# An attention and expert kernel with its expert hand-over reordered: result scaling on ScalarE, first slots planned from eleven blocks

## The chip, the core and the metric

The kernel runs on one core of a Trainium2 chip. The metric is device time in microseconds (us), median of three runs. The engines are TensorE (PE), VectorE (DVE), ScalarE (ACT), GpSimd (POOL) and SyncE (SP, which here only issues DMAs). Each works through its own instructions in order; semaphores tie them together.

## What is computed

Input are 3327 rows of 128 features, padded to 26 tiles of 128 rows (13 blocks of 256), and an adjacency matrix. A graph attention step comes first, then a transformer block with 4 query heads of 32 and 8 experts, of which each row takes two:

```python
x = x + _L0_gnn_ref(_layernorm(x), adj, Wq, Wk)      # cosine attention under adj
h = _rmsnorm(_layernorm(x), ln1_w)                    # q, k, v, rope, causal softmax
x2 = x + y @ wo.T
flat = _rmsnorm(x2, ln2_w)
probs = softmax(flat @ router_w.T)                    # top 2 of 8, weights normalised
for e in range(NE):
    hh = silu(flat @ w1[e].T) * (flat @ w3[e].T)
    out = out + weights[:, e:e + 1] * (hh @ w2[e].T)
```

## The kernel before

The graph step runs until about 340 us and is not touched. Three stages of the rest matter.

**Causal attention** (353 to 773 us). Query block i of 256 rows meets `slots(i)` = 2(i + 1) key tiles, so there are 182 tiles, numbered n = i(i + 1) + k by `tile_number`. For each tile TensorE makes the values (L1598) and the sums (L1609) from the exponentials of this tile, then the scores two tiles ahead (L1580). ScalarE makes the exponentials (L799). Each block's row maxima must be known before its scores. For them TensorE makes "fills": a fill is the scores of 128 queries and two heads against one key block (L1543), in one of three PSUM banks (`row_bank`), and VectorE reduces it (`row_max`, L1086). There are 364 fills. `fills_issued(n)` says how many are issued ahead of tile n; the blocks below AHEAD are filled before tile 0. When a block's last fill is out, VectorE takes its maximum (L1094), TensorE turns that (L1560, `maxima`), and VectorE writes the negated maxima into Qs (L1103, `negated_max`), on which the block's first scores wait. The fills go up by 2.4 a tile and end at tile 141.

**Routing along.** GROUPS collects blocks: 0 to 5, 6 to 8, 9 and 10, 11, and 12, the last (`LATER`). A group's routing is strung along the attention tiles after it: VectorE and TensorE alternate, a block's rows are turned (L1641) and routed (L1654), then VectorE picks the two experts (`first_choice`, `second_choice`), makes the shares and the slots (`slots_of`), and GpSimd scatters the rows to `slot_rows` in HBM (L612), sorted by expert. `early_plan` (L1283 to L1295) counts the full tiles of 256 slots per expert after 12 blocks, at tile COUNTED = 174, and gives the first 12 of the 33 slot tiles. SP may load those once the rows of 12 blocks are scattered.

**Experts** (from 773 us). For slot tile s TensorE turns the rows (`turn_slots`, L1752), makes the hidden products (`hidden_rows`, L1768: 18 multiplications) and the output (`expert_out`, L1781: 18 more). ScalarE copies the turned slots (L849), makes SiLU (L854) and rounds the gated product to its high half (L859); VectorE gates (L1377), makes the low half (L1382) and scales the result by the share (L1390, `scaled_result`), and GpSimd scatters it to `slot_outs` (L646). TensorE runs `hidden_rows(s + 2)` and `turn_slots(s + 4)` ahead of `expert_out(s)`. `hidden_rows` needs two PSUM halves of three banks each, so it waits for the gate of the tile two before; `expert_out` waits for the low half, and for the scaling of the tile before (`y_scaled`). The last block's routing lies among the first expert tiles. ScalarE must change its function table for a root or an exponential and again for SiLU (`load_table`, L732). At the end SP loads both results of every row (eight DMAs, L507), VectorE adds them (L1418, L1419) and SP stores.

## Time and profile before

| | us |
|---|---|
| runs, median (lowest to highest) | 931.97 (930.56 to 933.83) |
| profiled execution, own time | 931.4 |
| its span | 929.6 |
| busy in it: TensorE | 812.1 (87%) |
| VectorE | 708.1 (76%) |
| ScalarE | 552.9 (59%) |
| GpSimd | 262.2 (28%) |

All durations below come from that one execution. A busy share is a mean over stages with different limits: the timeline of a stretch says more. A timeline row gives start, duration, engine, line, operation, and in brackets the idle time before it and what ended that. Several instructions of a kind stand in one row with "x" and their number. TensorE's instructions overlap, and their ends are modelled, so distances between starts are better than durations.

### The profile page before, as it was taken

What the parts mean: (1) busy time and instruction counts of PE and PEld (TensorE: products, weight loads), DVE (VectorE), ACT (ScalarE), POOL (GpSimd) and SP (SyncE); (2) the same over time, 40 slices, a digit from 0 to 9 for tenths busy, and PEclk for the clock granted to TensorE, in tenths of its full rate; (3) what the DMA queues carried; (4) which work ended last, traced back from release to release, by engine and by line L of the source; (5) the groups of instructions that cost most, each with busy time, mean ns of one, the idle gap of its engine ahead of it and who ended that gap; (6) DMA issues with size and microseconds to landing.
All of it is one profiled execution on the core that took longest, in us unless ns stands there. A gap on an engine that the chain in (4) does not pass through costs nothing.

```text
span 929.6 us, 22459 instructions
## 1 busy us (share of the span) xinstructions
PE 812.1 (87%) x8297; PEld 551.8 (59%) x8297; DVE 708.1 (76%) x1517; ACT 552.9 (59%) x869; POOL 262.2 (28%) x300
## 2 busy tenths in 40 slices
PE   3679999999998877999988899998999987699980
PEld 2458888888886753545445444453454335588870
DVE  5879999999998458888776877868775234777763
ACT  3668888888887652546655344534456765466650
...
GB/s 320 138 2 148 158 243 191 149 216 227 148 188 128 41 80 200 154 152 150 149 106 1 1 28 39 7 2 24 14 1 1 26 10 50 47 76 63 77 49 220
DMA packets 57637, 93.51 MB, mean 101 GB/s; under 512 B 4749, under 2 KB 49001, under 8 KB 53691
## 3 DMA queue, kind: packets, MB, share of 16 engines
...
## 4 chain that ended last, share of the span: by engine, by line
PE 47%; DVE 29%; issue 14%; ACT 4%; POOL 4%; DMA 1%; SPq 0%; DVEq 0%; POOLq 0%; ACTq 0%
PE ps L1598 9%; PE ps L1580 9%; DVE cm L1086 7%; PE ps L1609 7%; PE ps L1768 6%; DVE U L981 6%; PE ps L1543 6%; DVE tmp L974 5%; PE ps L1781 3%; PE ps L1468 1%; POOL tmp L541 1%; POOL half_bytes L545 1%; PE ps L1624 1%; DVE half_bytes L950 1%; POOL slot_outs L646 1%
## 5 line engine op out<-in xcount | busy, mean ns | idle before, releaser
L799 ACT ACTIVATE tmp<-ps 128x1024 f32<-128x1024 f32 (+1 forms) x182 | 179.9, 992 | 188.6 <-PE ps L1580 159.6
L1086 DVE TENSOR_REDUCE cm<-ps 128x2 f32<-128x512 f32 (+1 forms) x364 | 222.0, 663 | 68.9 <-PE ps L1543 57.0
L1468 PE MATMUL ps<-half_bytes 128*128 128x256 f16 x1014 | 140.1, 276 | 1.4 <-DVE half_bytes L950 1.4
L1481 PE MATMUL ps<-Qs,U 128*128 128x257 f16 x676 | 131.8, 275 | 4.5 <-DVE U L981 2.8
L1483 PE MATMUL ps<-Qs,U 128*128 128x129 f16 x676 | 122.6, 221 | 0.0
L1598 PE MATMUL ps<-tmp,V 128*32 128x256 f32 (+1 forms) x1456 | 114.9, 387 | 8.2 <-ACT tmp L799 4.4
L720 ACT ACTIVATE tmp<-ps 128x512 f32<-128x512 f32 x169 | 100.9, 597 | 33.5 <-PE ps L1468 32.7
L974 DVE SCALAR_TENSOR_TENSOR tmp<-adj_bytes,tmp 128x512 f32<-128x512 int32 x169 | 115.4, 683 | 3.4 <-ACT tmp L720 2.8
L1543 PE MATMUL ps<-Ks,Qs 128*128 128x256 f16 (+1 forms) x728 | 109.9, 272 | 8.7 <-DVE cm L1086 5.3
L1580 PE MATMUL ps<-Qs,Ks 128*128 128x512 f16 (+1 forms) x364 | 111.5, 380 | 5.8 <-DVE U L1121 4.4
L981 DVE TENSOR_TENSOR U<-tmp,U 128x512 f16<-128x512 f32 x169 | 115.3, 682 | 0.1
L1609 PE MATMUL ps<-tmp,tab 128*32 128x256 f32 (+1 forms) x1456 | 111.1, 375 | 0.0
L725 ACT ACTIVATE U<-tmp 128x512 f16<-128x512 f32 x169 | 105.6, 625 | 6.8 <-DVE tmp L974 4.6
L1468 PEld LDWEIGHTS ps<-half_bytes 128*128 128x128 f16 x1014 | 93.5, 99 | 12.8 <-DVE half_bytes L950 1.8
L1543 PEld LDWEIGHTS ps<-Ks,Qs 128*128 128x128 f16 x728 | 69.0, 99 | 52.4 <-DVE cm L1086 14.3
L541 POOL TENSOR_TENSOR tmp<-tmp 128x512 f32<-128x512 f32 x13 | 16.5, 1267 | 253.5 <-DVE tmp L1067 253.5
L646 POOL DMA_INDIRECT slot_outs<-Qs x66 | 77.4, 1173 | 36.5 <-issue 18.3
L1481 PEld LDWEIGHTS ps<-Qs,U 128*128 128x128 f16 x676 | 66.1, 98 | 22.9 <-DVE U L981 14.6
L1768 PE MATMUL ps<-Qs,adj_bytes 128*128 128x256 f16 x594 | 72.5, 277 | 3.6 <-DVE tmp L1377 1.2
L612 POOL DMA_INDIRECT slot_rows<-adj_bytes,slot_of x52 | 51.0, 980 | 70.1 <-DVEq L1244 55.9
L1580 PEld LDWEIGHTS ps<-Qs,Ks 128*128 128x128 f16 x364 | 23.8, 98 | 76.2 <-issue 46.2
L1483 PEld LDWEIGHTS ps<-Qs,U 128*128 128x128 f16 x676 | 66.3, 98 | 1.3
(182 smaller groups left out, 1072.8 us busy)
## 6 DMA issues: line engine op xcount, KB each, us to landing
...
slot_outs<-Qs POOLq DMA_INDIRECT x66, 2.7
...
```

What stands on the lines that cost most here:

```text
L799: act.activation(dst, pair, ACT.Exp, scale=SCALE).then_inc(e_ready, 1)
L974: dve.scalar_tensor_tensor(out=Em[m % 3], in0=adj2[:, i % 2, 2 * p:2 * p + 2, :].rearrange("p t c -> p (t c)"), scalar=0.0, in1=Eg[m % 2], ...
L981: dve.tensor_tensor(Gl[m % GRING], Em[m % 3], Gh[m % GRING], ALU.subtract).then_inc(g_low, 1)
L1086: dve.tensor_reduce(cm[:, t, 2 * g:2 * g + 2, j:j + 1].rearrange("p h j -> p (h j)"), row_bank(a_seen)[:, 0:2 * keys].rearrange("p (h k) - ...
L1468: ins = pe.matmul(ps[:, m % GRING, w * BT:(w + 1) * BT], qa[:, 0, jt * P:(jt + 1) * P], ka[:, 1, i * BT:(i + 1) * BT], start=(k == 0), sto ...
L1481: pe.matmul(bank[:, 0:HW16], Gh[m % GRING][:, at:at + P], H16[:, 2 * j + w, :], start=(j == 0 and w == 0), stop=False, skip_group_check=True)
L1483: ins = pe.matmul(bank[:, 0:C + 1], Gl[m % GRING][:, at:at + P], H16[:, 2 * j + w, 0:C + 1], start=False, stop=(j == NB - 1 and w == 1), s ...
L1543: ins = pe.matmul(bank[:, h * keys:(h + 1) * keys], Qs[:, b, 2 * g + h, t * P:(t + 1) * P], Ks[:, g, j * BT:j * BT + keys], start=h == 0 o ...
L1580: ins = pe.matmul(out_, Ks[:, g, j * BT + u * P:j * BT + (u + 1) * P], Qs[:, i, 2 * g:2 * g + 2, q0:BT], start=True, stop=k >= 2)
L1598: ins = pe.matmul(ps[HD * h:HD * h + HD, 6, q0:BT], V[:, 2 * j + u, h // 2, :], E[n % EBUF][:, h * w:(h + 1) * w], start=k == 0, stop=k == ...
L1609: ins = pe.matmul(ps[HD * h:HD * h + HD, 6, BT + q0:2 * BT], ones[:, 0:HD], E[n % EBUF][:, h * w:(h + 1) * w], start=False, stop=k == slot ...
L1768: ins = pe.matmul(dst, wa[:, bass.ds(expert[s], 1), c * P:(c + 1) * P] .rearrange("p a c -> p (a c)"), fa, start=(q == 0), stop=(q == len( ...
```

## The change

The fills follow a new schedule: only blocks 0 and 1 are filled before tile 0, and each later block's fills are spread evenly up to three tiles (two for block 2) before its first tile, so that they end at tile 152. `early_plan` moves from tile 174 to tile 152 and counts 11 blocks in place of 12; SP waits for the rows of 11. Slot tiles 0 and 1 are turned inside attention, at tiles 176 and 178. `scaled_result` moves from VectorE to ScalarE for all 33 expert tiles. The last block's routing is put in another order among the expert tiles and uses PSUM bank 7, the plan is split over two tiles (`slot_plan`, `later_plan`), and ScalarE changes tables behind tiles 1 and 2. GpSimd scatters results 0 to 2 before it prepares the last block's rows. At the end ScalarE's queue issues four of the eight loads.

```diff
         def fills_issued(n):
 
-            return min(fills_up_to(NB), fills_up_to(AHEAD) + 12 * n // 5)
+            n0, f0 = 0, fills_up_to(AHEAD)
+            for b in range(AHEAD, NB):
+                n1, f1 = tile_number(b, 0) - (2 if b == AHEAD else 3), fills_up_to(b + 1)
+                if n <= n1:
+                    return f0 - (f0 - f1) * (n - n0) // (n1 - n0)
+                n0, f0 = n1, f1
+            return f0
...
-        AHEAD = 3
+        AHEAD = 2
...
-        COUNTED = group_start(LATER - 1) + chosen_at(LATER - 1) + 5
+        COUNTED = group_start(LATER - 2) + chosen_at(LATER - 2) + 5
+        COUNTED_TO = GROUPS[LATER - 2][1]
+        TURNED_AHEAD = [tile_number(LAST, slots(LAST) - 6), tile_number(LAST, slots(LAST) - 4)]
 
         def last_rows():
             return ps[:, 6, :]
+
+        def last_route():
+            return ps[:, 7, :]
...
-            sp.wait_ge(scattered, 16 * 4 * LAST)
+            sp.wait_ge(scattered, 16 * 4 * COUNTED_TO)
...
-                for k in range(2):
-                    sp.dma_start(Yk[k][:, t0:t1, :],
-                                 slot_outs[k * TP:(k + 1) * TP, :].rearrange("(p t) c -> p t c", p=P)[:, t0:t1, :]
-                                 ).then_inc(yk_in[c], 16)
+                sp.dma_start(Yk[0][:, t0:t1, :],
+                             slot_outs[0:TP, :].rearrange("(p t) c -> p t c", p=P)[:, t0:t1, :]).then_inc(yk_in[c], 16)
...
             place_rows(LATER)
+            scatter_results(0)
+            scatter_results(1)
+            scatter_results(2)
             f_scaled(LATER, LAST)
             f_halves(LATER, LAST)
             x_add(LATER, LAST)
-            scatter_results(0)
-            scatter_results(1)
+            scatter_results(3)
             for t in range(2 * LAST, NT):
                 scatter_rows(LATER, t)
-            for s in range(2, SLOT_TILES):
+            for s in range(4, SLOT_TILES):
...
+            def scaled_result(s):
+                k = s % RESULTS
+                act.wait_ge(y_done, s + 1)
+                if s >= RESULTS:
+                    act.wait_ge(y_out[k], 32 * (s // RESULTS))
+                for t in range(2):
+                    ins = act.activation(Y[k][:, t, :], slot_result(s)[:, t * C:(t + 1) * C], ACT.Copy,
+                                         scale=Sf[:, s % SLOTS_AHEAD, t, C + 1:C + 2])
+                ins.then_inc(y_scaled, 1)
...
+                    if n in TURNED_AHEAD:
+                        slots_turned(TURNED_AHEAD.index(n))
...
-            load_table(ACT.Sqrt)
-            roots(XR + 3 + LATER, 1, 2 * GROUPS[LATER][0], NT)
-            load_table(ACT.Exp)
-            likely(LATER)
-            load_table(ACT.Silu)
             for s in range(SLOT_TILES):
                 if s + 2 < SLOT_TILES:
                     silu(s + 2)
                 if s + 4 < SLOT_TILES:
                     slots_turned(s + 4)
+                scaled_result(s)
                 if s + 2 < SLOT_TILES:
                     gated_highs(s + 2)
+                if s == 1:
+                    load_table(ACT.Sqrt)
+                    roots(XR + 3 + LATER, 1, 2 * GROUPS[LATER][0], NT)
+                    load_table(ACT.Silu)
+                if s == 2:
+                    load_table(ACT.Exp)
+                    likely(LATER)
+                    load_table(ACT.Silu)
+            for k in range(RESULTS):
+                act.wait_ge(y_out[k], 32 * len(range(k, SLOT_TILES, RESULTS)))
+            for c, (t0, t1) in enumerate(FINAL):
+                act.dma_start(Yk[1][:, t0:t1, :],
+                              slot_outs[TP:2 * TP, :].rearrange("(p t) c -> p t c", p=P)[:, t0:t1, :]).then_inc(yk_in[c], 16)
...
-                dve.sem_inc(slots_ready, 1)
+                if g < LATER:
+                    dve.sem_inc(slots_ready, 1)
...
-            add_output(LAST)
-            out_moments(LAST)
-            mean_squares(LATER)
...
             gate(0)
             gated_rest(0)
+            add_output(LAST)
+            gate(1)
             weighted_turn(LAST)
-            gate(1)
-            keep_logits(LAST)
-            first_choice(LATER)
             gated_rest(1)
-            inverse_roots(LATER)
-            scaled_logits(LATER)
-            second_choice(LATER)
             for s in range(SLOT_TILES):
                 if s + 2 < SLOT_TILES:
                     gate(s + 2)
-                scaled_result(s)
+                if s == 0:
+                    keep_logits(LAST)
+                    first_choice(LATER)
+                if s == 1:
+                    second_choice(LATER)
                 if s + 2 < SLOT_TILES:
                     gated_rest(s + 2)
                 if s == 0:
-                    shares(LATER)
-                if s == 1:
+                    out_moments(LAST)
+                    mean_squares(LATER)
+                if s == 2:
+                    inverse_roots(LATER)
+                    scaled_logits(LATER)
                     slots_of(LATER)
                     plan_counts()
-                if s == 2:
+                if s == 3:
+                    shares(LATER)
+                    dve.sem_inc(slots_ready, 1)
+                if s == 4:
                     slot_plan()
+                if s == 5:
+                    later_plan()
...
+                if b == LAST:
+                    pe.wait_ge(ft_done, 5)
+                bank = row_bank(a_filled) if b < LAST else last_route()
                 for t in range(2):
...
+                if g == LATER:
+                    pe.wait_ge(ft_done, 7)
+                bank = (row_bank(a_filled) if g < LATER else last_route())[:, 0:n * NE].rearrange("p (t e) -> p t e", e=NE)
                 pe.matmul(bank, before16, chosen[:, t0:t1, :], start=True, stop=False, skip_group_check=True)
...
+                    if n in TURNED_AHEAD:
+                        turn_slots(TURNED_AHEAD.index(n))
...
-            turn_slots(0)
-            turn_slots(1)
             hidden_rows(0)
-            through_wo(LAST)
             turn_slots(2)
             hidden_rows(1)
+            turn_slots(3)
+            through_wo(LAST)
+            hidden_rows(2)
             turn_rows(LAST)
-            turn_slots(3)
-            hidden_rows(2)
-            route(LAST)
+            turn_slots(4)
+            pe.wait_ge(rows_read, a_filled)
             for s in range(SLOT_TILES):
                 if 3 <= s + 2 < SLOT_TILES:
                     hidden_rows(s + 2)
-                if s + 4 < SLOT_TILES:
+                if 5 <= s + 4 < SLOT_TILES:
                     turn_slots(s + 4)
+                expert_out(s)
+                if s == 0:
+                    route(LAST)
                 if s == 2:
-                    pe.wait_ge(y_scaled, 2)
                     ranks(LATER)
                     all_counts()
-                expert_out(s)
```

`later_plan` is the second half of the old `slot_plan` (`plan_tiles` and what follows); `early_plan` has COUNTED_TO for LAST, `early_counts` waits for one group less, and `turn_slots`, now also called within attention, waits for `rows_read`. Line numbers of the changed kernel lie 31 to 33 higher on TensorE and DVE.

On TensorE, around the early plan. Before, a row of counts (L1682) stands among plain attention tiles, of which each is values, sums and scores (three rows):

```order
2505 L1598 MATMUL ps<-tmp,V 32x256 x4
2506 L1609 MATMUL ps<-tmp,tab 32x256 x4
2507 L1580 MATMUL ps<-Qs,Ks 128x512 x2
2508 L1682 MATMUL ps<-chosen_sum,tab 128x8
2509 L1598 MATMUL ps<-tmp,V 32x256 x4
```

In the changed kernel fills (L1574) stand just ahead of it, and block 12's maxima (L1591) right behind. The scores of L1611 and L1614 (the causal mask) are block 12's first:

```order
2441 L1574 MATMUL ps<-Ks,Qs 128x256 x4
2442 L1629 MATMUL ps<-tmp,V 32x256 x4
2443 L1640 MATMUL ps<-tmp,tab 32x256 x4
2444 L1611 MATMUL ps<-Qs,Ks 128x512 x2
2445 L1717 MATMUL ps<-chosen_sum,tab 128x8
2446 L1591 MATMUL ps<-tab,m 4x128 x2
...
2452 L1611 MATMUL ps<-Qs,Ks 128x512
2453 L1614 MATMUL ps<-tab 128x2x128
```

The counts have moved 22 tiles up, to between the last fills and the last block's maxima. On VectorE the same place in the changed kernel has the plan between the last reductions of fills and the negated maxima (L1132); before, nothing but reductions stood there:

```order
1059 L1115 TENSOR_REDUCE cm<-ps 128x2 x2
1060 L1123 TENSOR_REDUCE m<-cm 128x8
...
1064 L1313 TENSOR_TENSOR counts<-ps,tab 1x88
...
1092 L1326 TENSOR_TENSOR used<-counts 1x8
...
1094 L1132 TENSOR_TENSOR Qs<-ps,tab 4x4x128 x2
```

So fourteen small instructions of the plan now stand ahead of the negated maxima in VectorE's queue.

On ScalarE, in the first expert tiles before (L854 SiLU, L849 slots, L859 high half, L665 root, L825 exponential):

```order
593 L854 ACTIVATE tmp<-ps 128x768
594 L849 ACTIVATE Qs<-ps 128x512
595 L859 ACTIVATE H<-tmp 128x768
596 L732 ACT_TABLE_LOAD
597 L732 ACTIVATE unused<-bias 128x1
598 L665 ACTIVATE stat<-stat,bias 128x2
599 L732 ACT_TABLE_LOAD
600 L732 ACTIVATE unused<-bias 128x1
601 L825 ACTIVATE H<-H 128x16
602 L732 ACT_TABLE_LOAD
```

and in the changed kernel (L846 SiLU, L841 slots, L858 scaling, L851 high half), from tile 3's SiLU on:

```order
603 L846 ACTIVATE tmp<-ps 128x768
604 L841 ACTIVATE Qs<-ps 128x512
605 L858 ACTIVATE Qs<-ps,Qs 128x128 x2
606 L851 ACTIVATE H<-tmp 128x768
607 L743 ACT_TABLE_LOAD
608 L743 ACTIVATE unused<-bias 128x1
609 L676 ACTIVATE stat<-stat,bias 128x2
610 L743 ACT_TABLE_LOAD
611 L743 ACTIVATE unused<-bias 128x1
612 L846 ACTIVATE tmp<-ps 128x768
```

The three loads in a row have become two pairs with a whole tile's work between them (the second pair stands behind the next L851), and each tile has two scalings more.

## Rows read from the trace of the kernel before

**Rows 1.** Timeline: first values of attention tiles, and one stretch of three fills.

```profile
598.55 0.64 PE L1598 MATMUL ps<-tmp,V 128*32 128x256 f32 x8
...
600.75 0.64 PE L1598 MATMUL ps<-tmp,V 128*32 128x256 f32 x8
...
601.13 1.88 DVE L1086 TENSOR_REDUCE cm<-ps 128x2 f32<-128x512 f32 x3
...
612.63 0.64 PE L1598 MATMUL ps<-tmp,V 128*32 128x256 f32 x8 [0.15 <-PE ps L1641]
...
616.06 0.64 PE L1598 MATMUL ps<-tmp,V 128*32 128x256 f32 x8
...
618.48 0.64 PE L1598 MATMUL ps<-tmp,V 128*32 128x256 f32 x8
...
621.02 0.64 PE L1598 MATMUL ps<-tmp,V 128*32 128x256 f32 x8
...
756.58 0.64 PE L1598 MATMUL ps<-tmp,V 128*32 128x256 f32 x8
...
758.12 0.64 PE L1598 MATMUL ps<-tmp,V 128*32 128x256 f32 x8
```

**Rows 2.** Timeline of TensorE: last sums of attention, and hidden product 7.

```profile
772.13 0.61 PE L1609 MATMUL ps<-tmp,tab 128*32 128x256 f32 x8
...
813.40 1.87 PE L1768 MATMUL ps<-Qs,adj_bytes 128*128 128x256 f16 x15
```

**Rows 3.** Busy time in the rhythm: stretch, its length, each engine, clock, DMA.

```profile
core 0: us, PE busy (x) PEld busy (x) DVE busy (x) ACT busy (x) POOL busy (x), PEclk, DMA share, GB/s
...
844.00:890.00 46.00, 45.28 (x537) 39.83 (x534) 32.91 (x55) 28.91 (x41) 32.11 (x28) 1.00 0.25 69
```

**Rows 4.** Timeline of the end: first and last load, last additions.

```profile
913.24 0.34 SPq L507 DMA_DIRECT2D X<-slot_outs  x1
...
916.80 0.44 SPq L507 DMA_DIRECT2D Ks<-slot_outs  x1
...
924.89 0.96 DVE L1418 TENSOR_TENSOR U<-U,X 128x768 f32<-128x768 f32 x1 [0.20 <-DMA Ks<-slot_outs]
```

**Rows 5.** Busy time around the first tile; columns as in rows 3.

```profile
353.00:362.40 9.40, 5.94 (x35) 2.71 (x32) 8.51 (x16) 1.21 (x3) 0.00 (x0) 0.86 0.44 103
362.40:387.60 25.20, 24.57 (x271) 12.93 (x271) 20.66 (x38) 11.91 (x16) 1.45 (x2) 0.95 1.04 221
```

**Rows 6.** Busy time: choices and shares, slots, early plan. Timeline: negated maxima.

```profile
712.90:717.95 5.05, 5.05 (x70) 1.86 (x62) 4.31 (x22) 3.06 (x5) 0.73 (x1) 1.00 0.00 0
720.60:722.85 2.25, 2.25 (x34) 0.79 (x27) 1.66 (x9) 1.62 (x2) 0.00 (x0) 1.00 0.03 7
762.95:767.05 4.10, 4.10 (x53) 1.44 (x47) 3.02 (x15) 3.02 (x3) 3.19 (x4) 1.00 0.15 51
...
703.58 1.28 DVE L1103 TENSOR_TENSOR Qs<-ps,tab 4x512 f16<-4x512 f32 x2 [0.42 <-PE ps L1560]
```

**Rows 7.** Lines of ScalarE and VectorE, 820 to 890 us: busy, mean ns, idle.

```profile
L859 ACT ACTIVATE H<-tmp 128x768 f16<-128x768 f32 x21 | 17.7, 843 | 11.2 <-DVE tmp L1377 11.2
L854 ACT ACTIVATE tmp<-ps 128x768 f32<-128x768 f32 x20 | 16.2, 810 | 14.8 <-PE ps L1768 14.8
L849 ACT ACTIVATE Qs<-ps 128x512 f16<-128x512 f16 x21 | 12.4, 592 | 0.0
...
L1377 DVE TENSOR_TENSOR tmp<-ps,tmp 128x768 f32<-128x768 f32 x21 | 20.1, 957 | 12.4 <-ACT tmp L854 12.4
L1382 DVE TENSOR_TENSOR H<-tmp,H 128x768 f16<-128x768 f32 x20 | 19.2, 958 | 7.9 <-ACT H L859 7.9
```

**Rows 8.** Timeline of a table switch; copies of ScalarE from PSUM, by shape.

```profile
788.62 1.28 ACT L732 ACT_TABLE_LOAD   x1
...
789.91 0.20 ACT L732 ACTIVATE unused<-bias 128x1 f32<-128x1 f32 x1
...
L760 ACT ACTIVATE tmp<-ps,small 128x256 f32<-128x256 f32 x13 | 6.1, 472 | 3.0 <-PE ps L1501 3.0
...
L764 ACT ACTIVATE V<-ps 128x128 f32<-128x128 f32 x13 | 3.4, 261 | 2.3 <-PE ps L1512 2.3
```

79 lines of the change are left out of this document (34 added, 45 removed).

## The prediction, made before the changed kernel was run

> **What bounds the kernel now.** I read the busy time by stage first, then the timeline inside each stage at its edges.
>
> The attention stage runs 182 tiles from 353 to 772.7 us. TensorE is the engine that is never far from busy: with no extra work a tile takes 1.54 us on it (the values of one tile start at 756.58, those of the next at 758.12), and 2.20 us when three fills (score blocks whose row maxima VectorE reads) lie in the tile [rows 1]. So a fill costs TensorE (2.20 - 1.54) / 3 = 0.22 us, while VectorE needs 1.88 / 3 = 0.63 us to reduce it [rows 1]. Two or three fills per tile fit under TensorE's tile; more work on VectorE than that makes TensorE wait, because only three banks of PSUM carry fills. Where a block is routed, the same limit shows by itself: a tile with three fills and a routing step takes 616.06 - 612.63 = 3.43 us, one with two fills and a routing step 621.02 - 618.48 = 2.54 us [rows 1]. The third fill costs 0.89 us there, not 0.22.
>
> The hand-over to the experts is the weakest place. Attention ends on TensorE at 772.13 + 0.61 = 772.7 us, and only the hidden product at 813.40 us starts an undisturbed rhythm [rows 2]. It is that of expert tile 7. In the rhythm a tile costs 46.0 / 13.4 = 3.42 us (537 multiplications in the stretch, 40 a tile), with TensorE busy 45.3 of 46.0 us [rows 3]. Seven hidden products, the five expert outputs before the eighth and the routing of the last block, undisturbed, are 7 x 3.42, less two outputs of about 1.2, plus about 2 = 23.5 us. They took 40.7, so 17 us are waits and slow columns. ScalarE's three table switches and VectorE's routing work stand in those queues.
>
> The end: eight loads fetch the results, issued from 913.24 to 916.80 us, and VectorE waits only 0.20 us ahead of its additions of the last chunk [rows 4].
>
> **Fills (AHEAD 2, new schedule).** Nothing is removed: 364 fills before and after. Twelve are taken from ahead of the first tile, where they fill 9.40 us with TensorE busy for 5.94 and VectorE for 8.51 [rows 5]. Beside tiles they cost TensorE 12 x 0.22 = 2.6 us, so 6.8 us are to be had at most. VectorE limits that: in the next 25.2 us it is busy for 20.7 [rows 5], which leaves 4.5 us of room for 8.5 us less the 2.5 of the four fills that the new schedule has not done by tile 12. I take 4.5 us gained, range 3 to 6.8. In the middle the new schedule falls 15 fills behind by tile 102 and 23 by tile 138, and it has fewer tiles with a third fill: of the nine routing tiles of the first two groups, five hold three fills before and one after. Four times (0.89 - 0.22) is 2.7 us, and about one fill less in each of two stretches where VectorE limits adds 1.3: 4 us gained, range 1 to 6. The 23 fills come back in tiles 142 to 152 at 0.22 us each, which is what they saved before.
>
> **The early plan moves into the last fills.** This is the price. Tiles 147 to 152 now hold 13 fills, and VectorE does there also the choices and shares of blocks 9 and 10 (5.05 us from start to end), their slots (2.25) and now the early plan (4.10) [rows 6]. The negated maxima of block 12 stand behind all of it (1.28 us) [rows 6], and TensorE cannot start the scores of block 12 without them. Sum on VectorE: 13 x 0.63 + 5.05 + 2.25 + 4.10 + 0.26 + 1.28 = 21.1, and about 0.8 for the hand-overs, 21.9 us. TensorE needs from tile 147 to those scores, at the end of tile 154, 8 x 1.54 + 13 x 0.22 + 0.6 = 15.8 us. So it waits about 6 us, range 3 to 8. Before, that stretch had no fills and the plan stood in tile 174, where VectorE had room.
>
> Turning slot tiles 0 and 1 inside attention adds 2 x 0.4 us to TensorE, 0.8 us; ScalarE's copies (0.59 each [rows 7]) lie in its idle time beside a tile of 1.54 us. The slots must have been loaded. The slots of blocks 9 and 10 are ready at 722.85 us in the rows of before [rows 6], and tile 176 comes 40 us later, so I cost that wait at nothing; without that cover it would be a load's landing, some 2 us.
>
> Attention in all: 4.5 + 4 - 6 - 0.8 = 1.7 us earlier, range 5 later to 6 earlier.
>
> **The hand-over.** The first hidden product can start at about 773.2 us, as its operands are ready; before, table load and copies came first, which is 3.3 us. Then I lay the two queues side by side with the durations of the rhythm: ScalarE 0.81 (SiLU), 0.59 (turned slots), 0.84 (high half), VectorE 0.96 and 0.96 [rows 7], a table switch 1.28 + 0.20 [rows 8]. VectorE's order now puts the last block's statistics, choices, shares and plan one behind each tile's pair, in six tiles and not in front. The outputs of tiles 0 to 2 then find everything ready and hidden product 4 ends near 789.5. There ScalarE makes its first pair of switches (3.2 us with the small root between) ahead of SiLU 4 and slots 6, and the ranks on TensorE wait for slots 6: 3.8 us of waiting, after which the next product may run at the lower clock for 1 us. The second pair (3.2 us) mostly fits into the lead that this gives. Of VectorE's extra pieces (2.1, 2.4, 1.8, 1.9 and 1.9 us behind tiles 2, 4, 5, 6 and 7) each lengthens the loop high half, low half, extra piece, gate, high half, from 2.9 to over 3.42 us. The lead of 3 us takes up half of them, and the rest shows as waits of 0.3 to 1 us at products 8 to 10 and 2 us in outputs. That puts hidden product 12 at 824 us, where before it is 813.4 + 5 x 3.42 = 830.5. **6.5 us gained**, range 3 to 11. What is late next is ScalarE.
>
> GpSimd: the last block's rows are now scattered behind result 3, and result 4 behind them. By the same queues the load of slot tile 12 lands at 816 and is wanted at 818. It is nearly open: 0 taken, 2 us in the range.
>
> **The rhythm.** VectorE loses two scalings of 128x128 a tile, and ScalarE gets them. The trace has none of that size on ScalarE with a scale per partition. The nearest rows are its copy of 128x128 from PSUM without one, 0.26 us, and its copy of 128x256 from PSUM with one, 0.47 [rows 8]. So the pair costs 0.52 to 0.94. I take 0.75, about the middle. ScalarE then has 0.81 + 0.59 + 0.84 = 2.24 and 0.75, 3.0 us of 3.42, and at 0.94 3.2. TensorE stays the bound, and 3.42 us a tile stays: nothing gained in some 20 tiles.
>
> **The end.** The last outputs no longer wait for VectorE to come round to the scaling behind a gate of 0.96: I take half of one gate, 0.5 us, range 0 to 1. Half of the loads go out on ScalarE's queue. SP issues its eight about 0.5 us apart, and VectorE's last additions, at 924.89, still waited 0.20 us for their chunk, 8 us after its issue [rows 4]: the transfers and the additions set the end, not the issue. I take 0.4 us, range 0 to 1. The Trainium skill says so as well (DMA: Bandwidth & Descriptors, Issuing engines are not separate DMA queues): loads started by different engines run on the same 16 DMA engines and interleave. By that rule the gain would be the issue time alone, and the rows agree.
>
> **Sum.** 1.7 + 6.5 + 0.5 + 0.4 = 9.1 us off the profiled execution's 931.4 us: 922.3. The median of the runs shown is 0.6 above that execution, so 922.9.
>
> A weighing on the switches. The change makes four of them where there were three, among expert tiles. In the rows a load takes 1.28 us and the next instruction starts 0.02 us behind it, 0.20 long [rows 8]. The Trainium skill (ScalarE: Activation LUTs, What ACT_TABLE_LOAD costs) puts a switch at about 2.66 us, with a drain of 1.38 in it. By the page's figure the four would take 10.6 us, an estimate from that page, and by the rows 5.9; no drain is seen in this trace.
>
> **Rivals.**
>
> *A. The stalls eat most of it.* VectorE's pile-up in tiles 147 to 154 costs 8 us and the head gives 3, and in the hand-over the two pairs of switches cost TensorE 3 us more. For it: VectorE is busy for 20.7 of 25.2 us already early on. Against it: the sum above already holds both. 931.97 - 1 = about 930 us.
>
> *B. ScalarE becomes the bound, slower.* Place: the tile rhythm. ScalarE works in order, so the scaling of tile s also waits for the output of s and holds the high half of s + 2 behind it. If pair and waits together exceed 3.42 - 2.24 = 1.18 us, each of 28 tiles grows by the excess. With a pair of 1.1 and today's wait for VectorE's gate kept (11.2 / 21 = 0.53 us a tile [rows 7]) a tile is 3.87, which costs 28 x 0.45 = 12.6 us: 922.9 + 12.6 = 935.5 us. Against it: that wait lies where the scaling now goes, and no row near it costs 0.55 a piece. The kernel is slower than before by it from a pair of 0.98 us with the wait kept in full, or from 1.5 us without.
>
> *C. The hand-over becomes clean.* ScalarE's lead hides the switches, TensorE goes through in 23.5 us from 773.2: 12 us gained and not 6.5, with attention 3 earlier: 915 us.
>
> *D. The change doesn't bring slots early*, so the products wait as before: then only attention and the end are left, 930 us. It goes with A.
>
> **Chances.** Forecast 0.63 (918 to 928), A with D 0.16, B 0.07, C 0.14. The range 914 to 931 leaves out B and the edges of the others. What a measurement here can tell from no change is about 0.3%, or 2.8 us. Faster by more than that (under 929.2): 0.63 + 0.14 + 0.05 of A = 0.82. Within: 0.11. Slower: 0.07.
>
> **What would show it.** First tile's values near 354 us and not 362.4. A wait of TensorE on VectorE's negated maxima ahead of block 12's scores, some us long, near tile 154. The first hidden product within 1 us of attention's end. Ranks that wait for ScalarE by about 4 us. Scalings of 0.3 to 0.45 us each and a rhythm of still 3.42. The forecast is wrong if the rhythm grows, if the first slots come late, or if the pile-up in tiles 147 to 154 costs over 8 us.

## The result, and the profile after

| us | before | changed |
|---|---|---|
| median, five runs each in turn on one chip | 932.19 (930.56 to 933.83) | 928.81 (928.44 to 931.23) |
| ratio of the times | | 0.9966, 95% interval 0.9953 to 0.9979 |
| profiled execution, own time (its span) | 931.4 (929.6) | 931.23 (929.4) |

The changed kernel is faster by 0.34%, 3.2 us. Forecast were 9.1: the sign is right, the size is not. Its profiled execution is the slowest of its five, so the two traces differ by 0.2 us only; their granted clocks over the whole span are 0.961, and 0.968 before. What follows adds up to that; the experiments then tell what belongs to the change and what to one execution.

I cut each trace at events that every variant has: the first fill of attention, the exponential of tile 144, the last sums of attention, the hidden products 12 and 32, and the end of the span.

| stretch, us | before | changed | changed less before |
|---|---|---|---|
| start to first fill | 341.0 | 341.5 | +0.5 |
| first fill to exponential of tile 144 | 365.1 | 357.6 | -7.5 |
| from there to the last sums | 66.1 | 77.8 | +11.7 |
| last sums to hidden product 12 | 58.5 | 53.3 | -5.2 |
| hidden product 12 to 32 | 68.2 | 69.2 | +1.0 |
| hidden product 32 to end | 30.8 | 30.1 | -0.7 |

The lines of before have moved by 1 to 37: row reductions are L1115, negated maxima L1132, exponentials L810, fills L1574, block 12's first scores L1611, values L1629, sums L1640, slots' turn L1753, hidden products L1805, gate L1409, low half L1414, high half L851; the turn of the maxima is L1591, the ranks of the last block L1704, the counts of the early plan L1717, and ScalarE's scaling is L858, its copy of the slots L841.

**The pile-up.** TensorE's timeline around block 12's first scores (start, duration, engine, line, operation, in brackets the idle time before it and what ended that):

```profile
708.74 0.82 PE L1574 MATMUL ps<-Ks,Qs 128*128 128x256 f16 x6
...
720.42 0.39 PE L1574 MATMUL ps<-Ks,Qs 128*128 128x256 f16 x2 [0.20 <-DVE cm L1115]
...
722.56 0.18 PE L1717 MATMUL ps<-chosen_sum,tab 128*128 128x8 f16 x1 [0.20 <-DVEq L1381]
724.29 0.38 PE L1591 MATMUL ps<-tab,m 128*4 128x128 f32 x2 [1.56 <-DVEq L1125]
...
730.07 0.59 PE L1611 MATMUL ps<-Qs,Ks 128*128 128x512 f16 x1 [2.86 <-DVEq L1137]
...
731.44 1.08 PE L1629 MATMUL ps<-tmp,V 128*32 128x256 f32 x8
732.30 1.08 PE L1640 MATMUL ps<-tmp,tab 128*32 128x256 f32 x8
```

and VectorE's in the same place:

```profile
724.86 0.24 DVE L1313 TENSOR_TENSOR counts<-ps,tab 1x88 f32<-1x88 f32 x1
...
728.40 0.16 DVE L1326 TENSOR_TENSOR used<-counts 1x8 f32<-1x8 f32 x1
728.59 1.28 DVE L1132 TENSOR_TENSOR Qs<-ps,tab 4x512 f16<-4x512 f32 x2
```

The early plan's fifteen instructions (fourteen were counted ahead of the prediction) run from 724.86 to 728.56 and the negated maxima behind them; TensorE stands at the scores for 2.86 us, after 1.56 at the maxima and several times 0.2 at fills. From the first fill of tile 147, at 708.74, to those scores it takes 21.3 us. Then its values and sums take 1.08 us a group of eight instead of 0.64 and 0.61. Busy time says why (stretch, its length, each engine's busy time, granted clock, DMA share):

```profile
core 0: us, PE busy (x) PEld busy (x) DVE busy (x) ACT busy (x) POOL busy (x), PEclk, DMA share, GB/s
353.00:362.40 9.40, 8.92 (x85) 4.57 (x86) 6.30 (x13) 4.26 (x8) 0.00 (x0) 0.82 0.46 109
362.40:387.60 25.20, 21.66 (x238) 11.46 (x236) 22.36 (x40) 10.04 (x12) 1.46 (x2) 1.00 1.02 214
...
348.30:386.20 37.90, 32.41 (x317) 16.80 (x316) 31.96 (x58) 14.25 (x21) 1.46 (x2) 0.92 0.80 176
...
731.55:736.90 5.35, 5.16 (x56) 1.92 (x56) 1.76 (x2) 4.00 (x6) 1.83 (x3) 0.82 0.18 49
...
844.00:890.00 46.00, 44.60 (x529) 39.20 (x529) 25.51 (x27) 35.69 (x69) 25.42 (x27) 1.00 0.25 70
```

The clock is 0.82 in the stretch behind the waits: some columns went at the lower of the two levels, 1.2 GHz, after TensorE had stood for 2.86 us. The first two rows answer to [rows 5], the last to [rows 3]. Tiles now start before 362.4 (TensorE busy for 8.92 us and not 5.94), and VectorE is then busy for 22.36 of 25.2 us, where before it was 20.66. The third row runs from the exponential of tile 0 to that of tile 12. Before, the same stretch is

```profile
347.80:387.60 39.80, 33.34 (x319) 17.15 (x319) 33.81 (x61) 14.23 (x21) 1.45 (x2) 0.91 0.82 177
```

so the clock was the same there in both, 0.92 and 0.91.

**The hand-over**, TensorE's timeline: last sums, hidden products 0, 5, 10 and 12, and the waits between:

```profile
776.85 0.61 PE L1640 MATMUL ps<-tmp,tab 128*32 128x256 f32 x8
777.68 2.14 PE L1805 MATMUL ps<-Qs,adj_bytes 128*128 128x256 f16 x18 [0.21 <-issue]
...
785.93 0.38 PE L1753 MATMUL ps<-tab,Qs 128*128 128x128 f16 x4 [0.90 <-DVEq L1199]
...
789.08 2.15 PE L1805 MATMUL ps<-Qs,adj_bytes 128*128 128x256 f16 x18 [1.05 <-issue]
...
798.81 0.17 PE L1704 MATMUL ps<-chosen,tab 128*128 128x16 f16 x1 [2.91 <-ACT Qs L841]
...
799.77 4.02 PE L1805 MATMUL ps<-Qs,adj_bytes 128*128 128x256 f16 x18 [0.66 <-issue]
...
821.84 2.14 PE L1805 MATMUL ps<-Qs,adj_bytes 128*128 128x256 f16 x18 [1.64 <-DVE tmp L1409]
...
825.04 0.40 PE L1753 MATMUL ps<-tab,Qs 128*128 128x128 f16 x4 [1.07 <-DMA Qs<-slot_rows]
```

The first product follows the last sums by 0.83 us; before it was 4.4. ScalarE's first pair of switches runs between these rows:

```profile
794.28 1.28 ACT L743 ACT_TABLE_LOAD   x1
...
797.39 0.79 ACT L846 ACTIVATE tmp<-ps 128x768 f32<-128x768 f32 x1
```

The ranks (L1704) wait 2.91 us for the slots that ScalarE copies behind its table switch, product 5 then takes 4.02 us for 2.14, product 10 waits 1.64 us for a gate, and slot tile 12's turn 1.07 us for its load.

**The rhythm**, ScalarE's and VectorE's lines from 820 to 890 us, as in [rows 7]:

```profile
L851 ACT ACTIVATE H<-tmp 128x768 f16<-128x768 f32 x21 | 17.7, 843 | 2.7 <-DVE tmp L1409 2.7
L858 ACT ACTIVATE Qs<-ps,Qs 128x128 f32<-128x128 f32 x40 | 12.5, 365 | 0.6 <-PE ps L1817 0.6
...
L1414 DVE TENSOR_TENSOR H<-tmp,H 128x768 f16<-128x768 f32 x20 | 19.2, 960 | 19.0 <-ACT H L851 19.0
```

A scaling costs ScalarE 0.36 us, a pair 0.63 in the timeline. The high half's wait for the gate went from 11.2 us to 2.7: that idle time holds the scalings now. The low half waits 19.0 us for the high half where it waited 7.9; the scaling now stands ahead of the high half.

**The end**, as in [rows 4]:

```profile
913.15 2.11 SPq L517 DMA_DIRECT2D X<-slot_outs  x4
913.15 2.35 ACTq L907 DMA_DIRECT2D Ks<-slot_outs  x4
918.22 1.09 DVE L1449 TENSOR_TENSOR U<-U,X 128x896 f32<-128x896 f32 x1 [13.07 <-DMA Ks<-slot_outs]
...
924.70 0.95 DVE L1449 TENSOR_TENSOR U<-U,X 128x768 f32<-128x768 f32 x1
```

Both queues have issued everything by 915.5, and the last chunk's additions come 0.19 us earlier than before. From hidden product 32 to the first load it takes 13.8 us for 14.4.

### The profile page after: what moved, and what is told of

Its sections match the earlier page's. It is cut to its first block, busy times and chain, and to the rows that moved or that the text cites. A ratio compares the mean times of both kernels' runs of the same rounds, so it can differ in the third digit from the quotient of the medians.

```text
span 929.4 us, 22465 instructions
## 1 busy us (share of the span) xinstructions
PE 812.7 (87%) x8297; PEld 553.2 (60%) x8297; DVE 691.3 (74%) x1451; ACT 572.5 (62%) x937; POOL 251.4 (27%) x300
## 4 chain that ended last, share of the span: by engine, by line
PE 47%; DVE 29%; issue 14%; ACT 4%; POOL 3%; DMA 2%; DVEq 0%; POOLq 0%; SPq 0%; ACTq 0%
PE ps L1629 9%; PE ps L1611 8%; PE ps L1640 7%; PE ps L1574 6%; PE ps L1805 6%; DVE U L1010 6%; DVE cm L1115 6%; DVE tmp L1003 5%; PE ps L1817 3%; POOL tmp L550 1%; POOL half_bytes L554 1%; PE ps L1499 1%; PE ps L1655 1%; ACT tmp L810 1%; DMA Ks<-slot_outs 1%
## 5 line engine op out<-in xcount | busy, mean ns | idle before, releaser
L810 ACT ACTIVATE tmp<-ps 128x1024 f32<-128x1024 f32 (+1 forms) x182 | 179.9, 993 | 183.9 <-PE ps L1611 156.9
L1115 DVE TENSOR_REDUCE cm<-ps 128x2 f32<-128x512 f32 (+1 forms) x364 | 222.8, 663 | 81.1 <-PE ps L1574 66.2
L1629 PE MATMUL ps<-tmp,V 128*32 128x256 f32 (+1 forms) x1456 | 115.3, 388 | 10.6 <-ACT tmp L810 6.7
L1611 PE MATMUL ps<-Qs,Ks 128*128 128x512 f16 (+1 forms) x364 | 111.8, 381 | 10.0 <-DVE U L1150 5.3
L1574 PE MATMUL ps<-Ks,Qs 128*128 128x256 f16 (+1 forms) x728 | 111.8, 273 | 8.5 <-DVE cm L1115 5.7
L1640 PE MATMUL ps<-tmp,tab 128*32 128x256 f32 (+1 forms) x1456 | 111.3, 376 | 0.0
L1574 PEld LDWEIGHTS ps<-Ks,Qs 128*128 128x128 f16 x728 | 69.8, 99 | 53.1 <-DVE cm L1115 12.6
L655 POOL DMA_INDIRECT slot_outs<-Qs x66 | 65.3, 990 | 62.7 <-ACT Qs L858 50.7
L1805 PE MATMUL ps<-Qs,adj_bytes 128*128 128x256 f16 x594 | 72.5, 278 | 6.5 <-issue 3.5
L621 POOL DMA_INDIRECT slot_rows<-adj_bytes,slot_of x52 | 51.8, 997 | 77.0 <-DVEq L1274 61.9
L1611 PEld LDWEIGHTS ps<-Qs,Ks 128*128 128x128 f16 x364 | 23.8, 98 | 81.1 <-issue 41.2
```

Source lines behind the costliest of these rows:

```text
L810: act.activation(dst, pair, ACT.Exp, scale=SCALE).then_inc(e_ready, 1)
L1115: dve.tensor_reduce(cm[:, t, 2 * g:2 * g + 2, j:j + 1].rearrange("p h j -> p (h j)"), row_bank(a_seen)[:, 0:2 * keys].rearrange("p (h k) - ...
L1574: ins = pe.matmul(bank[:, h * keys:(h + 1) * keys], Qs[:, b, 2 * g + h, t * P:(t + 1) * P], Ks[:, g, j * BT:j * BT + keys], start=h == 0 o ...
L1611: ins = pe.matmul(out_, Ks[:, g, j * BT + u * P:j * BT + (u + 1) * P], Qs[:, i, 2 * g:2 * g + 2, q0:BT], start=True, stop=k >= 2)
L1629: ins = pe.matmul(ps[HD * h:HD * h + HD, 6, q0:BT], V[:, 2 * j + u, h // 2, :], E[n % EBUF][:, h * w:(h + 1) * w], start=k == 0, stop=k == ...
L1640: ins = pe.matmul(ps[HD * h:HD * h + HD, 6, BT + q0:2 * BT], ones[:, 0:HD], E[n % EBUF][:, h * w:(h + 1) * w], start=False, stop=k == slot ...
```

## The experiments

Ratios are to the kernel before on the same chip. "To 12" is the time from the last sums to hidden product 12, "12 to 32" that between these products.

### Where the plan stands

```diff
-        COUNTED = group_start(LATER - 2) + chosen_at(LATER - 2) + 5
+        COUNTED = tile_number(LAST, 2)
```

> The changed kernel with the early plan at tile 158 in place of 152, behind block 12's negated maxima; nothing else moves. Theory P (the plan is half of the pile-up): VectorE has 4.1 us less ahead of the negated maxima, TensorE's wait of 2.86 us at block 12's first scores goes and with it the slow columns behind: attention's last sums start at about 773 in place of 776.85, total 925 (923.5 to 926). Theory F (the late fills alone make it): the plan's instructions only filled gaps of VectorE, attention ends at most 1 us earlier, total 928 to 929. Theory H (what attention gains, the hand-over gives back, because its own chain sets the time): attention ends 3 to 4 us earlier, hidden product 12 as before, total 928 to 929.

Measured: 926.15 us, ratio 0.9948 (0.9936 to 0.9961). This interval still touches that of the change (0.9953 to 0.9979), so the traces have to carry the reading. The wait at the first scores is gone. From tile 144 to 156 it takes 30.6 us in place of 32.5, and 29.0 in five of the later runs with the plan here. The whole from tile 144 to the last sums went only from 77.8 to 76.5, because in this execution columns went slow twice, behind the maxima and further on:

```profile
720.35 0.38 PE L1591 MATMUL ps<-tab,m 128*4 128x128 f32 x2 [1.94 <-DVEq L1125]
...
721.12 1.08 PE L1640 MATMUL ps<-tmp,tab 128*32 128x256 f32 x8
...
745.13 1.08 PE L1629 MATMUL ps<-tmp,V 128*32 128x256 f32 x8 [2.07 <-ACT tmp L810]
```

The wait of 2.07 us for an exponential stands in every variant there, before and changed; the slow columns behind it (1.08 us for 0.64) only in some. Eight runs have the plan at tile 158 with this fill schedule. From tile 144 to the last sums they take 73.4 to 73.5 (five of them), 74.3 and, with the last of the runs and this one, 76.4 and 76.5 us; the three with the plan at tile 152 have 77.8, 77.8 and 77.1. So the plan in the last fills costs 4.2 us between the typical ones (77.6 less 73.4), 3.3 between the means. Hand-over unchanged (53.0): theory P holds, H falls.

### The fill schedule

Old schedule in the changed kernel, plan left at tile 152:

```diff
+            return min(fills_up_to(NB), fills_up_to(AHEAD) + 12 * n // 5)
...
-        AHEAD = 2
+        AHEAD = 3
```

> The changed kernel with the fill schedule of the kernel before (three blocks ahead, 2.4 a tile, last fill at tile 141) and all else as changed. Theory P: the new schedule is a net loss of 3 to 5 us once the plan stands in its last fills: attention's last sums start 0.8 us later than in the kernel before, at 772.9, and the total is 924.5 to 926. Theory G (the prediction's sum: head and middle bring 8.5 us, against a pile-up of 6): the total is 2.5 us worse than that of the changed kernel, 931.

Two blocks ahead as in the change, but with 3 fills a tile until the old schedule is reached at tile 20:

```diff
+            return min(fills_up_to(NB), fills_up_to(AHEAD) + 3 * n, fills_up_to(AHEAD + 1) + 12 * n // 5)
```

> The changed kernel with two blocks filled ahead, then 3 fills a tile until tile 20, then the schedule of the kernel before (last fill at tile 141). It has the head of the change without its middle and end. Theory P with a head worth 3 to 4.5 us: attention's last sums start near 769.5, total 920.5 to 923. Theory N (the head brings nothing, since VectorE is the bound there and must do the same reductions): equal to the run with the old fills, within 1 us.

Measured: 927.22 us, 0.9959 (0.9943 to 0.9974), and 925.98 us, 0.9945 (0.993 to 0.996). Both totals lie above what theory P gave, by 1 and 3 us, and the first interval covers that of the change; the stages tell more. Behind the first fill, in us:

| | tile 12 | tile 24 | tile 144 | last sums |
|---|---|---|---|---|
| before | 46.6 | 74.6 | 365.1 | 431.2 |
| old schedule | 48.5 | 76.5 | 365.6 | 430.8 |
| head only | 44.7 | 74.2 | 363.2 | 428.4 |
| changed | 44.8 | 71.8 | 357.6 | 435.4 |
| changed, plan at 158 | 44.5 | 71.5 | 355.0 | 431.5 |
| the same, seven later runs | 42.8 to 45.5 | 69.8 to 72.6 | 354.6 to 357.6 | 428.1 to 431.6 |

Head only against the old schedule, the head is worth 3.8 us at tile 12, 2.3 once the fills are made up and 2.4 at the last sums: less than theory P's 3 to 4.5, but theory N is out. The kernel before, with the old schedule too, was 1.9 us quicker at tile 12 than the run with the old schedule, at a clock of 0.91 from tile 0 to 12 and not 0.84. What the new schedule has gained on the way (7.5 to 11 us at tile 144) is mostly paid back: with the plan out of the way the new schedule ends where "head only" ends (428.4), or up to 3 us later. The fills that are late (19 at tile 144) come back at 0.22 us each, 4.2 of the 8.2 us more from tile 144 on (73.4 for 65.2). The rest is put down to VectorE, which makes choices and shares there; that was not tried by itself. The plan's place alone costs nothing: in both runs here it stands at tile 152 with no fills around it, and from tile 144 to the last sums they take 65.2 us, the kernel before 66.0. It costs only together with the late fills.

Could the last fills be spread better? From tile 123 three a tile, from 140 one:

```diff
+            return max(f0, fills_up_to(NB) - max(153 - n, 0) - 2 * max(140 - n, 0))
```

> The kernel of the run with the plan at tile 158, with block 12's last fills brought forward: from tile 140 to 152 one fill a tile in place of two or three, and three a tile in tiles 123 to 139. Theory F (what is left of the pile-up is VectorE's reductions beside its choices, shares and slots): tiles 144 to 156 take 24 to 25 us in place of 28.1, tiles 120 to 144 take 1.5 to 2.5 us more than 51.3, attention ends 1.5 to 3 us earlier, total 923.5 to 925. Theory Z (a fill costs the same wherever it stands): attention ends within 1 us of 431.5 us behind its first fill, total 926.

Measured: 924.66 us, 0.9913 (0.9897 to 0.9929); the run of the final loads, below, is the one to compare on the same chip (0.9925), and the plan is at tile 158 in both. The stretch from tile 120 to the last sums is 124.6 us, and 124.7 with the schedule as changed: what was taken from tiles 144 on (69.2 for 73.5) was paid ahead of them (tiles 120 to 144 take 55.4 us for 51.3). Theory Z: moved, not gained. The 28.1 us of the expectation run to the exponential of tile 155; to that of tile 156 it was 30.6, and here it is 24.8.

### Attention alone

The kernel before with the new fill schedule and the plan at tile 152 over 11 blocks, all experts as before (the same lines as in the change).

> The kernel before with the attention part of the change alone: the new fill schedule, and the early plan at tile 152 over 11 blocks. No slots are turned within attention, and the experts are as before. It measures the term that failed, by itself. Theory P, by the sum of the runs so far (head and middle net of the fills still owed 2.4 us gained against the old schedule, the plan inside the last fills 4.5 us lost, the clock of the stretch within 1.5 us): attention ends 432.5 to 435 us behind its first fill in place of 431.2, product 12 at 58 to 59.5 behind it as before, ratio 1.001 to 1.004. Theory G, the prediction's terms (8.5 gained, 6 lost): attention ends at 428.7, ratio 0.997 or less.

Measured: 934.60 us, ratio 1.0027 (1.0014 to 1.0040): **slower, 2.5 us**. Attention takes 434.7 us for 431.2, and the same wait stands at the same place (its scores are L1588):

```profile
728.68 0.57 PE L1588 MATMUL ps<-Qs,Ks 128*128 128x512 f16 x1 [2.86 <-DVEq L1115]
```

Theory G, the prediction's terms, asked for 0.997. This is the term that failed, measured by itself.

### Scaling on ScalarE

The scaling back on VectorE in the changed kernel, behind `gate(s + 2)`:

```diff
                 if s + 2 < SLOT_TILES:
                     gate(s + 2)
+                scaled_result(s)
```

> The changed kernel with the scaling of results back on VectorE, behind the gate of tile s + 2, as the kernel before has it. Theory R (ScalarE's two scalings slow the rhythm from 3.40 to 3.48 us a tile, and do nothing for the hand-over): rhythm 3.40, total 927. Theory S (taking them off VectorE is what shortened the hand-over, where VectorE has the routing pieces): products 8 to 12 start 2 to 4 us later, total 930 to 933. Attention ends as in the changed kernel in both.

And the kernel before with nothing but the scaling on ScalarE:

> The kernel before with the scaling of results moved to ScalarE (ahead of the high half) and nothing else. Theory R (ScalarE's scaling costs the rhythm 0.04 to 0.06 us a tile and gives 0.4 to 0.7 us at the end): attention unchanged, product 12 within 1 us of 58.5 us behind the last sums, products 12 to 32 in 69.0 to 69.5 in place of 68.2, last product to span end 30.2 in place of 30.8, ratio 0.999 to 1.002. Theory S (it shortens the hand-over, as VectorE has the routing pieces there): product 12 at 55 to 57, ratio 0.997 to 0.998. The prediction's rival B (ScalarE becomes the bound): over 71 us for products 12 to 32, ratio over 1.003.

Measured: 930.25 us, 0.9984 (0.9966 to 1.0002), and 932.59 us, 0.9993 (0.9982 to 1.0004). The first lies in theory S's range, but its twelve executions spread from 924.91 to 933.66 us, so the stages have to tell. With VectorE scaling, "to 12" is 53.4 (changed: 53.3) and "12 to 32" 68.4 (69.2); with ScalarE scaling alone 59.2 (before: 58.5) and 69.6 (68.2). So it did nothing for the hand-over, against theory S, and costs the rhythm 0.04 to 0.07 us a tile. All traces agree: from product 12 to 32 the four with VectorE scaling there take 68.2 to 68.4 us, the twelve with ScalarE scaling 68.8 to 69.7. Theory R's gain at the end did not show in the second (31.0 for 30.8 us behind product 32). Of rival B there is no sign.

### Final loads on one queue

The changed kernel with the plan at tile 158, and all eight loads on SP's queue:

```diff
+                for k in range(2):
+                    sp.dma_start(Yk[k][:, t0:t1, :],
...
-            for c, (t0, t1) in enumerate(FINAL):
-                act.dma_start(Yk[1][:, t0:t1, :],
```

> The kernel of the run with the plan at tile 158, with all eight final loads back on SP's queue. Theory D (the transfers and additions set the end): last additions and span end within 0.3 us of the run before, total 926.0 to 926.5. Theory Q (the issue on one queue sets it): the first additions start 0.3 us earlier or later but the last ones 0.4 to 1 us later, total 926.6 to 927.

Measured: 925.35 us, 0.9925 (0.9909 to 0.9940). From the first load's issue to the start of the last addition it takes 12.65 us, with two queues 12.51. Half the loads on a second queue bring 0.1 us in this pair. Over all traces it is more: the twelve with two queues take 12.10 to 12.54 us, the four with one 12.64, 12.65, 13.16 and 13.84. The first additions start 4.64 to 5.09 us behind the first issue with two queues and 4.71 to 4.73 with one. Theory D's 0.3 us holds for the pair; by all traces the second queue is worth 0.1 to 0.5 us against the two quicker ones.

### The table switches and what stands behind them

All from here on have the plan at tile 158. Without the four loads (the last block's root and exponential are not computed, a SiLU stands in the place of each, and so its shares are not right), and with both pairs of switches one tile later:

```diff
-                if s == 1:
+                if s == 2:
                     load_table(ACT.Sqrt)
...
-                if s == 2:
+                if s == 3:
                     load_table(ACT.Exp)
```

> The kernel of the run with the plan at tile 158, without the four table loads among the expert tiles: the last block's root and exponential are made with the SiLU function instead, so the shares of the last block's rows are left wrong, while their choice of experts and the order of all work stay. It prices the switches. Theory W (they cost TensorE 2.91 us of waiting at the ranks and the slow columns of hidden product 5 behind it): from attention's last sums to hidden product 5 it takes 17.5 to 18.5 us in place of 22.9, to product 12 48 to 50 in place of 53.0, total 921.5 to 923.5. Theory V (VectorE's extra pieces set product 12 whatever happens at 5): product 5 comes 5 us earlier, product 12 at most 1 us, total 925 to 926.

> The kernel of the run with the plan at tile 158, with both pairs of table switches one tile later (behind the high halves of tiles 4 and 5). The slots of tile 6, for which the ranks on TensorE wait, are then copied ahead of the first pair. Theory W: the ranks wait for nothing, hidden product 5 comes at 17.5 to 19 us behind the last sums in place of 22.9, and VectorE waits 1 to 2 us for the root and for the exponential, so product 12 is 1 to 3 us earlier, total 923 to 925. Theory V: product 5 is early, but VectorE, held up by the two waits, brings product 12 at 53 or later, and the total is 926 to 928.

Measured: 921.98 us, 0.9876 (0.9855 to 0.9897), and 925.50 us, 0.9924 (0.9908 to 0.9941). The ranks go through in both, and the next wait is already there. Later switches:

```profile
789.25 0.17 PE L1704 MATMUL ps<-chosen,tab 128*128 128x16 f16 x1 [0.25 <-ACT Qs L841]
790.19 2.14 PE L1805 MATMUL ps<-Qs,adj_bytes 128*128 128x256 f16 x18 [0.65 <-issue]
795.42 0.38 PE L1753 MATMUL ps<-tab,Qs 128*128 128x128 f16 x4 [3.10 <-DVEq L1334]
```

Without switches:

```profile
796.10 0.59 PE L1752 MATMUL ps<-tab,Qs 128*128 128x128 f16 x4 [2.43 <-DVEq L1333]
```

The turn of slot tile 7 waits for VectorE's read of the counts, which lie in the same bank 7. "To 12" is 51.8 and 52.3, only 1 to 2 us better than with the switches (53.0 to 54.0). Theory W gave 48 to 50 for the first: it was wrong, as a wait hidden behind the first took its place. Part of it is the clock: in both, product 3 takes 3.7 us at slow columns in place of 2.15, and product 5, which took 4.02, is at full speed. The slow columns changed places.

So the reads were moved ahead of the low half of tile 4:

```diff
+                if s == 2:
+                    slots_read(LATER)
+                    plan_counts()
                 if s + 2 < SLOT_TILES:
                     gated_rest(s + 2)
```

> The run with the switches one tile later, and with VectorE's two reads of PSUM bank 7 (the ranks and the counts of the last block) ahead of the low half of tile 4 and not behind the root and the slots. It asks what stands behind the ranks. Theory B (in the run with later switches the turning of slot tile 7 waited 3.10 us for these reads, because bank 7 carries both): that wait falls under 0.5 us, product 6 comes 2.5 to 3.5 us earlier, product 12 is at 49.5 to 51 us behind the last sums in place of 52.3, total 2 us less than the run with the later switches (925.5, ratio 0.9924 to the kernel before), so a ratio of 0.989 to 0.991. Theory V (VectorE's extra pieces set product 12): product 6 is earlier, product 12 stays at 52 to 52.5, ratio 0.992 to 0.993.

Measured: 922.36 us, 0.9888 (0.9872 to 0.9904), 0.36% below the run with later switches. Product 7 comes at 28.6 us and not at 31.8, product 12 at 50.6: theory B for the wait and for the time. About half of the gain is lost again, all of it by product 8, as the turn of slot tile 9 waits 1.91 us; for what, the profile does not show. Then one stretch of three table loads, and VectorE's pieces cut in two, the first half in the time in which it waits for the high half:

```diff
+                if s == 3:
+                    shares(LATER, 1)
+                if s == 4:
+                    slot_plan(1)
+                if s == 5:
+                    later_plan(1)
                 if s + 2 < SLOT_TILES:
                     gated_rest(s + 2)
```

> As the run with the early reads, and besides: one stretch of three table loads behind the high half of tile 4 (root, exponential, SiLU) in place of two pairs, and VectorE's shares, slot plan and later plan each cut in two, the first half in the 0.9 us in which VectorE waits for the high half anyway, the rest behind the low half. Theory V (each whole piece of 1.7 to 1.9 us lengthens the loop of gate, high half, low half, gate, over 3.42 us and so holds products 8 to 10): the wait of 1.6 us ahead of product 10 goes, product 12 at 47.5 to 49.5 us behind the last sums, ratio 0.986 to 0.989. Theory L (product 12 hangs on the loads of slot tile 12, which follow the scattering of result 4): the turn of slot tile 12 waits 2 us or more and product 12 stays at 51 to 52, ratio 0.990 to 0.992.

Measured: 921.07 us, 0.9885 (0.9865 to 0.9905), product 12 at 50.4: against the run before, nothing that the totals or product 12 show. The wait at product 10 fell from 1.6 to 0.91 us, and the load of slot tile 12 took its place:

```profile
810.59 2.14 PE L1831 MATMUL ps<-Qs,adj_bytes 128*128 128x256 f16 x18 [0.91 <-DVE tmp L1427]
814.34 0.40 PE L1779 MATMUL ps<-tab,Qs 128*128 128x128 f16 x4 [1.61 <-DMA Qs<-slot_rows]
```

Neither theory holds in full: the ratio is in V's range, the wait at the load is theory L's, at 1.61 us and not 2 or more. By the program that load must wait for the later plan, for the last block's rows and for result 4, whose scatter stands on GpSimd behind the four of those rows; which of them it was, no run separated. In the version at the end, which has the same order up to tile 7, product 12 comes at 48.9 us: product 3 took 2.13 us there and 3.68 here. So between two executions slow columns move product 12 by as much as these repairs.

### Slots turned behind attention

```diff
-                    if n in TURNED_AHEAD:
-                        turn_slots(TURNED_AHEAD.index(n))
...
+            turn_slots(0)
+            turn_slots(1)
             hidden_rows(0)
```

> The run with the plan at tile 158, but slot tiles 0 and 1 turned and copied behind attention as in the kernel before, not at tiles 176 and 178. Theory K (this is the whole head start): the first hidden product starts 4.0 to 4.4 us behind the last sums in place of 0.8, attention ends 0.8 us earlier, product 12 at 55.5 to 56.5 in place of 53 to 54, total 2.5 us more than the run with the plan at tile 158, ratio 0.9965 to 0.998. Theory M (a later wait, for ScalarE's switch at the ranks, swallows it): product 12 within 0.8 us of 53 to 54, ratio 0.993 to 0.995.

ScalarE's two copies move likewise. Measured: 930.20 us (924.21 to 933.09), 0.9949 (0.9921 to 0.9978), too wide to tell 2.5 us. In the trace the first product is 4.4 us behind the last sums, and product 12 at 59.5, against 53.0 to 54.0 with the slots turned ahead and 58.5 in the kernel before. The waits in between stay, 3.06 us at the ranks and 1.64 at the turn of tile 7, and several products run at slow columns:

```profile
777.08 4.02 PE L1803 MATMUL ps<-Qs,adj_bytes 128*128 128x256 f16 x18 [0.41 <-issue]
...
781.32 2.66 PE L1803 MATMUL ps<-Qs,adj_bytes 128*128 128x256 f16 x18
...
800.68 0.17 PE L1704 MATMUL ps<-chosen,tab 128*128 128x16 f16 x1 [3.06 <-ACT Qs L841]
```

Hidden products 0, 1, 5 and 6 together take 3.7 us more here than at 2.14 each, and product 5 alone takes 1.9 more in the run with the plan at tile 158. That accounts for 1.8 us of the growth from 3.6 us at product 0 to about 6 at product 12. And the traced execution is the slowest of five, at a granted clock of 0.960; the quickest, 924.21 us, had 0.971. If that one took as long behind product 12 as this one (99 us) and its attention ended no earlier than in any trace with the plan at tile 158 (768.7), its product 12 came at 55 us or before, an estimate. So the early turns give 3.6 us at the first product: it comes 4.4 us behind the last sums in the four traces without them and 0.8 in the twelve with them. That they account for the whole gain of the hand-over, and the new order of the last block's routing for none, is what this one trace suggests, and it is not shown.

### A version that beats both

The run with split pieces, with the scaling of tiles 8 to 27 on VectorE:

```diff
             def scaled_result(s):
+                if 8 <= s < 28:
+                    return
```

> The run with early reads, merged switches and split pieces, with the scaling of tiles 8 to 27 back on VectorE; the first eight and the last five stay on ScalarE. Theory R (ScalarE's pair costs the rhythm 0.04 us a tile, and helps only where VectorE has something else to do): products 12 to 32 take 68.4 to 68.7 in place of 69.2, last product to span end 29.8, total 0.5 to 0.8 us less than the run with split pieces (ratio 0.9885), so 0.9877 to 0.988. Theory E (the rhythm's 0.04 us come from elsewhere): 69.2 and no difference.

Measured: 919.67 us, ratio **0.9868** (0.9851 to 0.9885). From product 12 to 32 it takes 68.3 us for 69.2 with ScalarE scaling throughout; this is the third pair that says so. The stretch that answers to [rows 3]:

```profile
840.00:886.00 46.00, 45.22 (x543) 39.95 (x541) 32.59 (x53) 28.66 (x41) 32.03 (x27) 1.00 0.23 66
```

543 multiplications where the changed kernel had 529. The kernel before had 537, with 68.2 us from product 12 to 32, so the count is the rougher measure. The interval overlaps that of the run before it, so the total alone does not show the 0.8 us; the rhythm does. The head-only fills, whose attention was among the shortest, were not put together with this version.

## Why the prediction was wrong

Between the two traces, attention falls 5.9 us short of the forecast, the hand-over 1.3, the rhythm 1.0, the start 0.5 and the end 0.2. The steps that failed are two terms of attention, the head and the middle, taken at 8.5 us together and worth 2.4 at its end. Rival A (about 930 us, a head of 3 us) came nearer to the time than the forecast; its pile-up of 8 us and its dearer switches did not come.

- **Head: failed.** The prediction put 4.5 us on it, out of 6.8 at most. The first values do come early, at 355.66 for 362.41 us. But in the two profiled executions only 1.8 us are left at tile 12 (46.6 to 44.8), of which four fills still owed are 0.9. "VectorE limits that ... leaves 4.5 us of room" counted busy time as if it could be filled up to the brim; VectorE reached 22.36 of 25.2. The clock does not explain it: it was 0.92 from tile 0 to 12 for 0.91 before. But the kernel before had a quick execution there, as the same schedule took 1.9 us longer in two other traces, at 0.84. Between the runs with the old schedule and with the head only, the head is worth 3.8 us at tile 12 and 2.4 at the end of attention.
- **Middle: too large.** "Four times (0.89 - 0.22)" and two fills less gave 4. In the profiled pair tiles 12 to 144 shrank from 318.5 to 312.8 us, by 5.7, of which 15 further fills owed at 0.22 are 3.3: 2.4 us are left. Together with the head 3.3 in place of 8.5. Netted over the end of the stage, with the plan elsewhere, the middle is worth nothing, or costs up to 3 us.
- **Pile-up: right.** The prediction had 21.9 us on VectorE from tile 147 to block 12's first scores, and TensorE waiting 6 of them. Measured are 21.3 us. Over the whole end of the stage it is 11.7 less 4.2 for the owed fills and 0.8 for the turns: 6.7, with the slow columns in it. The wait at the first scores was named with its place and cause. The run with the plan elsewhere gives the plan itself 3.3 to 4.2 of it.
- **Attention in all**: 1.7 us earlier forecast, 4.2 later in the profiled pair, 2.5 slower by the time of the run with attention alone. The three traces with the new fills and the plan at tile 152 take 433.2 to 435.4 us, the two of the kernel before's schedule and plan 431.2 and 431.6. This is the miss.
- **Hand-over: size near, the split open.** 6.5 us forecast, 5.2 measured. First product within 1 us, ranks waiting (2.91, forecast 3.8), a slow product behind (1.9 us, forecast 1), 1.64 us at product 10 (forecast 0.3 to 1): all there. The prediction put 3.3 of the 6.5 us on the early first product, which came 3.6 us earlier, and the rest on the new order of VectorE's pieces. Of that rest at most 1.6 us is there, and the one trace without early turns has none of it. The load of slot tile 12 was taken at 0, with 2 in the range; it waits 1.07. What is late next was said to be ScalarE; the waits found one behind the other are four: ScalarE's switch, the shared bank, VectorE's pieces, the load of slot tile 12.
- **Rhythm: missed by 1 us in 20 tiles.** 3.42 was to stay; products 12 to 32 take 69.2 us for 68.2. The pair costs 0.63, below the 0.75 assumed, and ScalarE is far from full. It is the scaling's place ahead of the high half, as the low half's wait of 19.0 us for 7.9 suggests; that it is the place and not the engine was not tried.
- **End: 0.9 forecast, 0.7 behind product 32.** Of that 0.6 lies ahead of the first load (forecast 0.5) and 0.1 in the loads (forecast 0.4; 0.1 to 0.5 by all traces). The Trainium skill (DMA: Bandwidth & Descriptors, Issuing engines are not separate DMA queues) holds that loads from different engines share the same transfer engines, so that a second one saves the issue time alone. The traces agree: the last load is issued 2.2 us earlier behind the first, and the last addition starts 0.1 us earlier (12.54 for 12.64 us).
- **Table switches: right.** The first pair, with the root between, holds ScalarE from 794.28 us to the next SiLU at 797.39, 3.1 us, as reckoned from the rows (3.2). The Trainium skill (ScalarE: Activation LUTs, What ACT_TABLE_LOAD costs) would have it at 5.3, an estimate of two switches at its 2.66; the measurement decides.
